# Last attention layer of a graph network: two strips weighed on GpSimd, the last norms reordered

### Which function is being tuned?

```python
def _L3_gnn_ref(h, adj, W_l, W_r, W_v, a, ln_g, ln_b):
    Wlh = (h @ W_l).reshape(n, H, D)
    Wrh = (h @ W_r).reshape(n, H, D)
    pair = Wlh[:, None, :, :] + Wrh[None, :, :, :]
    pair = jnp.where(pair >= 0, pair, NEG_SLOPE * pair)
    e = jnp.einsum('ijhd,d->ijh', pair, a)
    e = jnp.where((adj != 0)[:, :, None], e, MASK_VAL)
    alpha = jax.nn.softmax(e, axis=1)
    v = (h @ W_v).reshape(n, H, D)
    agg = jnp.einsum('ijh,jhd->ihd', alpha, v).reshape(n, OUT_DIM)
    mu = jnp.mean(agg, axis=-1, keepdims=True)
    var = jnp.mean((agg - mu) ** 2, axis=-1, keepdims=True)
    y = (agg - mu) * jax.lax.rsqrt(var + LN_EPS) * ln_g + ln_b
    return jax.nn.relu(y)
...
x = _layernorm(x + _L3_gnn_ref(x, adj, ...), axis=-1)   # the output
```

### What does the change do?

Strips 8 and 9 are weighed by GpSimd and not by VectorE. VectorE weighs strip 7 ahead of the first weights, starts the second weights ahead of tile 0's last norm, and subtracts the means of tiles 1 to 3 before the last power is waited for. Of the three products that follow, that of tile 3 is ScalarE's.

```diff
+    BY_POOL = (1, 3, 5, 8, 9)
...
     def by_pool(k):
-        return k % 2 > 0 and k < ROUND[1]
+        return k in BY_POOL
...
             for t in range(T):
-                sp.wait_ge(S("out_ready"), t + 1)
+                if t < T - 1:
+                    sp.wait_ge(S("out_ready"), t + 1)
+                else:
+                    sp.wait_ge(S("last_out_ready"), 1)
                 sp.dma_start(out[t * P:(t + 1) * P, :], u[:, t, :]).then_inc(S("out_written"), DMA)
...
-            for k in range(1, ROUND[1], 2):
+            for k in BY_POOL:
                 weigh_rows(k)
...
             weigh_rows(6)
+            weigh_rows(7)
             weights(0)
-            weigh_rows(7)
             result(0)
             first = last_spread(0)
-            weigh_rows(8)
-            weigh_rows(9)
             residual3(0, first)
             second = spread(0)
+            weights(1)
             last_norm(0, second)
-            weights(1)
             result(1)
             first = last_spread(1)
             residual3(1, first)
             second = spread(1)
-            last_norm(1, second)
+            for t in range(1, T):
+                V.tensor_scalar(cand[:, t, :], u[:, t, :], mv[:, t, 0:1], None, ALU.subtract).then_inc(S("centred"), 1)
+            dve.wait_ge(S("rstd_ready"), second)
+            dve.wait_ge(S("centred"), T - 1)
+            for t in range(1, T - 1):
+                V.tensor_scalar(u[:, t, :], cand[:, t, :], rstd[:, t:t + 1], None, ALU.mult).then_inc(S("out_ready"), 1)
...
             seg_weights(1)
+            act.wait_ge(S("centred"), T - 1)
+            act.wait_ge(S("rstd_ready"), 3 * len(X_GROUPS) + len(LAST_NORMS))
+            Sc.mul(u[:, T - 1, :], cand[:, T - 1, :], rstd[:, T - 1:T]).then_inc(S("last_out_ready"), 1)
...
                     if by_pool(k):
-                        pe.wait_ge(S("pool_weighed"), k // 2 + 1)
+                        pe.wait_ge(S("pool_weighed"), BY_POOL.index(k) + 1)
```

### What does the profiler show before the change?

How to read it: one execution, slowest core, us unless ns; L and a number is a source line. 1 busy time by engine, 2 the same in 40 slices (tenths; PEclk the granted TensorE clock), 3 DMA queues, 4 the chain that set the end, 5 groups by cost and what they waited for, 6 DMA issues and landing times.

```text
span 156.9 us, 2723 instructions
## 1 busy us (share of the span) xinstructions
PE 118.0 (75%) x946; PEld 82.6 (53%) x948; DVE 116.5 (74%) x344; ACT 61.8 (39%) x138; POOL 56.7 (36%) x118
## 2 busy tenths in 40 slices
PE   0554494989998896789999898899999879980000
PEld 0121162766765575556886577346485779970000
DVE  7879999768856954866656699785497990988972
ACT  3652585299003430145742581674326431300000
POOL 8157777777777777110004001200002420030120
PEclk9999999999999999999999999999999999999555
DMA  5954222122212231000000000000000000000001
GB/s 166 325 142 113 80 50 53 48 48 59 53 41 54 47 65 46 4 0 0 4 0 0 0 0 0 6 0 0 0 4 2 0 4 0 0 2 17 0 0 50
DMA packets 5765, 5.82 MB, mean 37 GB/s; under 512 B 1652, under 2 KB 4471, under 8 KB 5751
## 3 DMA queue, kind: packets, MB, share of 16 engines
q0 software_dynamic: 1280, 2.62, 7.0%
q1 hardware_dynamic: 4470, 3.02, 6.5%
HBM read 5.38 MB, written 0.26 MB: 36 GB/s over the span
## 4 chain that ended last, share of the span: by engine, by line
PE 38%; DVE 33%; issue 10%; POOL 9%; ACT 5%; DMA 2%; POOLq 1%; DVEq 0%
POOL by_edge L385 7%; PE bank L1684 6%; DVE lists L445 3%; PE bank L1718 3%; DVE hot_col L494 3%; PE bank L1574 2%; PE bank L1545 2%; PE bank L1703 2%; PE bank L1398 2%; DMA by_edge<-in_L_gnn_edge_table_dram,edge_at 2%; DVE by_edge L506 2%; DVE lists L475 2%; PE bank L1343 2%; POOL rstd L394 2%; DVE hot_row L488 2%
## 5 line engine op out<-in xcount | busy, mean ns | idle before, releaser
L385 POOL DMA_INDIRECT by_edge<-in_L_gnn_edge_table_dram,edge_at x40 | 40.5, 1012 | 16.9 <-issue 11.6
L394 POOL TENSOR_TENSOR rstd<-var_eps,half_neg 128x1 f32<-128x1 f32 (+2 forms) x13 | 8.7, 671 | 55.7 <-DVE var_eps L706 32.5
L1343 PE MATMUL bank<-keep,ones 128*128 128x512 f16 x43 | 13.7, 429 | 3.7 <-DVE squares L440 3.7
L1398 PE MATMUL bank<-by_edge 128*128 128x128 f32 x80 | 11.7, 285 | 2.4 <-DVE by_edge L514 2.0
L408 POOL TENSOR_TENSOR arena<-by_edge,arena 128x512 f32<-128x512 f32 x3 | 3.7, 1246 | 23.3 <-DVE arena L939 20.9
L1398 PEld LDWEIGHTS bank<-by_edge 128*128 128x128 f32 x80 | 10.0, 191 | 3.8 <-issue 2.6
L1718 PE MATMUL bank<-arena,by_edge 128*128 128x136 f32 x80 | 10.5, 282 | 0.6 <-DVE arena L948 0.6
L834 DVE TENSOR_TENSOR lists<-bank,lists 128x512 f32<-128x512 f32 x10 | 6.9, 690 | 5.5 <-ACT lists L1268 5.5
L1096 ACT ACTIVATE near<-place,centre 128x128 f16<-128x128 f16 (+3 forms) x17 | 8.3, 533 | 6.3 <-DVE centre L469 6.3
L1718 PEld LDWEIGHTS bank<-arena,by_edge 128*128 128x128 f32 x80 | 9.7, 190 | 0.8 <-DVE arena L948 0.8
L1387 PE MATMUL bank<-early,hot_col 128*128 128x128 bf16 x120 | 9.0, 229 | 1.0 <-DVE by_edge L514 0.7
(11 more groups left out here) (224 smaller groups left out, 277.9 us busy)
## 6 DMA issues: line engine op xcount, KB each, us to landing
A<-in_adj_dram SPq DMA_DIRECT2D x4, 256.0 KB, 3.6
by_edge<-in_L_gnn_edge_table_dram,edge_at POOLq DMA_INDIRECT x40, 2.7
x<-in_x_dram SPq DMA_DIRECT2D x1, 256.0 KB, 5.0
early<-in_x_t_dram SPq DMA_DIRECT2D x1, 256.0 KB, 3.8
out_dram<-u SPq DMA_DIRECT2D x4, 64.0 KB, 1.6
early<-in_L_gnn_w_hh_dram SPq DMA_DIRECT2D x1, 192.0 KB, 4.0
early<-in_L_gnn_w_ih_dram SPq DMA_DIRECT2D x1, 192.0 KB, 4.6
w<-in_L_gnn_W_dram SPq DMA_DIRECT2D x2, 64.0 KB
```

The source lines that it names most:

```text
L385: G.indirect_dma_start(out=t_edge[:, k, c, :], out_offset=None, in_=edge_table, in_offset=bass.IndirectOffsetOnAxis(ap=edge_at[:, k, c:c + ...
L394: G.tensor_tensor(rstd[:, a:b], var_eps[:, a:b], half_neg[:, a:b], ALU.pow).then_inc(S("rstd_ready"), 1)
L1343: MM(bank[:, b, :], ones16[:, :], keep16[:, :], start=True, stop=True)
L1398: last = MM(bank[:, AGG, a * P:(a + 1) * P], t_edge[:, k, c, :], to_row[:, k, c, :], start=False, stop=False, skip_group_check=True)
```

### How long did it take before?

| What | before |
|---|---|
| time, median of 3 (lowest to highest) | 160.35 us (159.71 to 160.92) |
| time of the profiled execution, and its span | 159.08 us, 156.9 us |
| VectorE, GpSimd busy over the span | 116.5 us, 56.7 us |
| ScalarE's exponential for tile 0 | 134.13 to 134.35 us |
| ScalarE's copies of strips 8 and 9 | 134.26 to 135.31 us |
| first addition of tile 0's result (L985) | starts at 135.49 us |
| GpSimd's first power of tile 0 (L394) | 137.94 to 138.87 us |
| last instruction of VectorE ends | 154.21 us |

### What was predicted before the run?

The prediction took TensorE's sums of tiles 1 to 3 and VectorE's chain of tile 0 to bound the second weights, then VectorE alone to the end. Gains of 0.55 and 0.25 sum to 0.8 us: 159.6 us, range 158.8 to 160.4.

### What happened to the run time?

New time over old: 0.9927, so faster.

| What | before | changed |
|---|---|---|
| time, median of 20 runs each | 160.45 us | 159.43 us |
| ratio, 95% interval | | 0.9927 (0.99 to 0.9954) |
| the same comparison, made once more (23 and 12 runs) | 159.96 us | 159.92 us |
| ratio, 95% interval | | 0.9971 (0.9913 to 1.0029) |
| time of the profiled execution, and its span | 159.08, 156.9 us | 159.9, 157.8 us |

The medians are of all runs; the ratios leave out the runs that took over 1.5% more than the fastest of their kernel. The profiled execution of the changed kernel is the longer one of the two, so its absolute times can't be laid beside those of before. The code ahead of the first weights differs only in the place of strip 7, so that start is taken as zero in all that follows.

What follows compares the result with a forecast made beforehand.

Steps and rivals of the forecast that it cites:

- The second weights start 0.55 us earlier.: Start of the weights of tiles 1 to 3: a gain of 0.55 us, taken between 0.9 without collisions and a start near 141.3.
- 0.3, 0.36 and 0.34 us off: VectorE's chain of tile 0: 0.3 for strip 7 gone, 0.36 for strips 8 and 9, 0.34 for the last norm moved.
- its start near 141.3 us: Second weights if GpSimd holds the result's additions: start near 141.3 us, against 141.70 before and 140.8 without collisions.
- Strips 8 and 9 leave VectorE, which gives back 0.36 us.: Tile 0's chain on VectorE: 1.29 us of strips go, but 0.93 covered GpSimd's power, so about 0.36 comes back.
- Tile 0's last norm, 0.34 us, moves behind the second weights.: On VectorE, the norm of 0.34 us moves into a wait for ScalarE of 0.31 us.
- TensorE's wait of 0.64 us for strip 8 goes, and its sums end that much earlier.: TensorE's sums of tiles 1 to 3 lose a 0.64 us wait and end near 140.7 us, against 141.34.
- GpSimd's strips hold the additions of tile 0's result by 1.0 to 1.8 us.: GpSimd's strips, about 1.08 us each, run over VectorE's result of tile 0; its additions can be held 1.0 to 1.8.
- The last transfer is issued 0.25 us earlier.: Kernel's end: subtractions inside the 0.97 us power wait, third product on ScalarE; last transfer issued perhaps 0.25 us earlier.
- Sum 0.8 us, and no change beyond 1% likeliest.: Whole kernel: 0.55 + 0.25 = 0.8 us; chances: over 1% faster 0.15, within 1% 0.79, over 1% slower 0.06.

### Why the prediction came out as it did

The main cause: VectorE no longer waits 0.66 us for tile 0's last power, nor makes tile 0's last product (0.34 us), before it starts to join the sums of tiles 1 to 3. Times here count from the start of the first weights, those of tile 0, since the stretch ahead of them varies from one execution to the next; the second weights are those of tiles 1 to 3. The second weights start after 7.85 us and not 8.42, the span ends after 23.04 and not 23.62, and with that order alone undone in the changed kernel they are 8.85 and 24.04. The order is worth 1.00 us there, and yet the whole change only 0.57, since GpSimd's two products hold two additions of tile 0's result for 1.40 us. With the strips left on VectorE the additions are not held, but then TensorE's sums bind, and the second weights start after 7.88 us.

The measured gain was 1.0 us by the medians of 20 runs (ratio 0.9927, 0.99 to 0.9954) and less in a second comparison (0.9971, 0.9913 to 1.0029). The traces account for 0.58 us, all behind the first weights, in both traces of the changed kernel. Ahead of them the change gains nothing: at a granted clock of 1.00 from 25 to 45 us the code of before reaches the first weights at 133.28 us and the changed code, with the two strips back on VectorE, at 133.23; at 0.91 it is 134.46 and 134.45. At equal mean clock the changed kernel's runs are 0.50 us faster (standard error 0.12). So the gain above 0.58 us in the first comparison is most likely the draw of the clock; the mean clocks of its runs of the kernel before are not on record, so that this draw made all of it is not shown.

- *The second weights start 0.55 us earlier.* Measured: 0.57. The number is right, the way to it is not, and the nearness is luck. On VectorE's chain the prediction took 0.3, 0.36 and 0.34 us off, 1.0 in all, and put 1.0 to 1.8 us of held additions on; that gives no gain, so its start near 141.3 us doesn't follow from its own terms. In the traces 0.22 (strip 7 gone), 0.75 (strips 8 and 9 gone) and 1.00 us (the order) came off and 1.40 went on. Two terms were too small by 1.05 us together, and that made up for the collision.
- *Strips 8 and 9 leave VectorE, which gives back 0.36 us.* It gave back 0.75, from the end of the second addition to the first step that needs tile 0's first power (3.12 us before, 2.37 after). The prediction took the power's 0.93 us as it stood; it took that long wherever VectorE's two strips ran beside it, and 0.57 to 0.58 us in the kernels in which they had left. The first step of the norm (0.34) now lies beside the power too.
- *Tile 0's last norm, 0.34 us, moves behind the second weights.* It gave back 1.00 us (from the first step that needs the first power to the second weights, 2.33 us before and 1.33 after): with the product its wait of 0.66 us for the last power goes as well, and the prediction left that wait out. That the product fits into VectorE's wait for ScalarE was right: from the start of the second weights to the big product it is 1.26 us in both kernels.
- *TensorE's wait of 0.64 us for strip 8 goes, and its sums end that much earlier.* They end 7.16 us after the first weights and not 8.06, so 0.90 earlier: without the gap two groups of sums (1.09 and 0.96 us) become one of 1.78. But VectorE's chain of tile 0 then ended after them, held by GpSimd. By single steps, one after the other, the second weights come 0.32 us earlier with the new order alone in the kernel before, where TensorE's sums then bind, 0.22 more with strip 7 ahead of the first weights (and the new end), and 0.03 more with strips 8 and 9 on GpSimd.
- *GpSimd's strips hold the additions of tile 0's result by 1.0 to 1.8 us.* Right: 0.64 and 0.76, 1.40 in all. When GpSimd only wrote these rows, and did not read, the additions took 0.43 and 0.29 us again and the weights started after 7.19 us. The Trainium skill, "SBUF — State Buffer", section "SBUF: two separate sides", calls the port pair that the two engines share an exclusive lock, held for a whole instruction; the trace agrees as far as the ends show it: neither addition ends before the product beside it, the first ends 0.28 us after the first product's end, the second 0.15 us after the second product's.
- *The last transfer is issued 0.25 us earlier.* This step failed. VectorE ends 0.38 us sooner after the last variance, but SyncE needs 1.31 us for three issues in a row, from the moment the first of the three tiles is ready. That tile is ready 0.06 us sooner, and with the old end put back the issues started 0.05 us later. The products of the second and third tile were already hidden behind the issue of the first.
- *Sum 0.8 us, and no change beyond 1% likeliest.* The traces give 0.58; what is missing is the 0.25 us for the end of the kernel, of which 0.05 came. Taken off the 160.35 us of before, 0.58 gives 159.8 us, which lies in the range as the measured 159.43 does; and no change beyond 1% came true (ratio 0.9927).

### What carries over to other kernels?

Before work is handed from VectorE to GpSimd, look for what VectorE will do at that moment: here two additions with two operands in SBUF stood still for 1.40 us while GpSimd took 2.30 us for the handed-over work, and the move was worth 0.03 us though it removed a TensorE wait. Ask first whether the engine that bounds the end waits for something that its next work does not need; moving independent work into that wait gave more than either engine move, and the wait counts as well as the instruction that is moved. Where several transfers leave back to back, speed up the first one: the readiness of the last counts only if it comes later than the issues ahead of it. And add up the terms of a chain before a gain is taken from them: here terms that gave no gain stood beside a forecast of 0.55 us, and two reliefs that were sized too small hid it.

### What did the runs show of the hardware?

- GpSimd's product of 128x512 takes 1.08 us and its write of the same rows 0.5 us; only the product lengthens VectorE's additions of two SBUF operands (0.43 to 1.07, 0.29 to 1.05 us).
- Of two GpSimd products issued back to back (2.30 us), VectorE's waiting addition got in between them: it ended at 137.82 us, before GpSimd's second product ended at 138.76, and the next addition was held again. VectorE was stopped twice, by one product each time, and GpSimd's second product took 1.27 us and not 1.08.
- In both pairs of strips that overlap, the one that starts second is held. In the kernel before, a strip of GpSimd that started at 120.72 us, 0.04 us behind a strip of VectorE, took 1.59 us and VectorE's 0.69; at 125.79 us GpSimd started 0.03 us ahead and took 1.08 and VectorE's strip 1.60.
- SyncE's issues of 64 KB to HBM take 0.36 to 0.43 us each, so three take 1.31 us. They set the end of this kernel: faster products of the second and third tile gained next to nothing.
